# Sign-weight loads moved from the GpSimd queue to the sync queue, and three weight waits moved to their first use

## The edit

The eight loads of the sign weight are issued by the sync engine, behind its first four input loads, and no longer by GpSimd. They keep the single staging buffer and their waits. GpSimd issues the four big weight loads straight after the biases. TensorE waits for wq, wk and wv each ahead of the first projection that reads it, and no longer ahead of its first instruction.

```
@@ @block.sync
                 e.dma_start(out=xt[:, t0 % 4, :], in_=x[s, j*P:(j+1)*P, :]).then_inc(dIn[t0 % 4], 16)
+            for c in range(8):
+                if c >= 1:
+                    e.wait_ge(sSw, c)
+                    e.wait_ge(gStg, 16 * c)
+                e.dma_start(out=stg[:, 0, :], in_=wfT[c*P:(c+1)*P, :]).then_inc(gStg, 16)
             for t in range(NT):
@@ @block.gpsimd
                 e.dma_start(out=bias_dst[:, :], in_=bias_src).then_inc(gBias, 16)
-            for c in range(8):
-                if c >= 1:
-                    e.wait_ge(sSw, c)
-                    e.wait_ge(gStg, 16 * c)
-                e.dma_start(out=stg[:, 0, :], in_=wfT[c*P:(c+1)*P, :]).then_inc(gStg, 16)
             e.dma_start(out=wq[:, :, :], in_=wqT.rearrange("(c p) d -> p c d", p=P)).then_inc(gWq, 16)
@@ @block.tensor
             e.wait_ge(sSw, 8)
-            e.wait_ge(gWq, 16)
-            e.wait_ge(gWk, 16)
-            e.wait_ge(gWv, 16)
             e.wait_ge(gOnes, 1)
...
+                if t == 0:
+                    e.wait_ge(gWq, 16)
                 if t >= 1:
                     e.wait_ge(sVb, t)
                 proj(e, u1fm[:, t % 2, :], wq, pA2[:, :], bqr, tQ,
...
+                if t == 0:
+                    e.wait_ge(gWk, 16)
                 proj(e, u1fm[:, t % 2, :], wk, pA2[:, :], bkr, tK,
                      hw=(vKbQ, 2 * t + 1))
...
+                if t == 0:
+                    e.wait_ge(gWv, 16)
                 proj(e, u1fm[:, t % 2, :], wv, pA2[:, :], bvr, tV,
                      hw=(vKbK, 2 * t + 1))
```

## The program it belongs to

```
def L0_attn(x, Wq, bq, Wk, bk, Wv, bv, Wo, bo):      # 16 heads of 64
    Q = phi(heads(x @ Wq.T + bq)); K = phi(heads(x @ Wk.T + bk)); V = heads(x @ Wv.T + bv)
    # phi(a) = elu(a) + 1
    KV  = einsum('bhnd,bhne->bhde', K, V)
    out = einsum('bhnd,bhde->bhne', Q, KV)
    out = out / (einsum('bhnd,bhd->bhn', Q, K.sum(axis=2))[..., None] + 1e-6)
    return merge_heads(out) @ Wo.T + bo

def L0_ffn(x, weight):
    return einsum('bsi,oi->bso', x, sign(weight))

# x: (32, 2048, 1024) float32, all weights (1024, 1024)
x = x + 0.5 * L0_ffn(layernorm(x), W)
x = x + L0_attn(layernorm(x), ...)
x = x + 0.5 * L0_ffn(layernorm(x), W)
```

## Baseline

| | |
|---|---|
| time, median of 3 runs | 2119.82 us (2118.80 to 2119.94) |
| the profiled execution's own time | 2119.83 us |
| its span, slowest core (core 3) | 2118.2 us (the cores: 2113.0 to 2118.2) |
| mean granted TensorE clock | 0.992 to 0.993 |
| busy, share of the span | TensorE 83%, ScalarE 58%, VectorE 36%, GpSimd 7% |
| start of the first TensorE instruction | 104.07 us |
| ScalarE's eight signs | start 23.06 to 64.30 us |

### Its profile

One profiled execution on the slowest core, in us unless ns is written; L12 is line 12 of the kernel. 1 busy time (PEld: TensorE's weight loads), 2 busy tenths in 40 slices (PEclk: granted clock), 3 DMA queues, 4 the chain that ended last, 5 costly groups with the idle time before them and its releaser, 6 DMA issues.

```text
span 2118.2 us, 33066 instructions; the slowest of 8 cores (2113.0 to 2118.2 us)
## 1 busy us (share of the span) xinstructions
PE 1768.3 (83%) x10784; PEld 793.1 (37%) x10784; DVE 759.6 (36%) x2049; ACT 1233.4 (58%) x2025; POOL 151.7 (7%) x282
## 2 busy tenths in 40 slices
PE   0089989989998998988998998878888888888887
PEld 0033333333333333333333333334444444444443
DVE  2033333333333333333333333134344434434443
ACT  1156776676676677666677677634444444444443
POOL 1000000000000001000000000001110110011010
PEclk9999999999999999999999999989999999999999
DMA  3932222222222223222222222123333333333332
GB/s 99 153 77 86 69 87 89 67 86 87 75 79 87 79 75 117 89 64 86 79 76 87 80 75 77 60 79 125 115 110 125 119 118 113 125 115 110 125 122 78
DMA packets 134630, 199.34 MB, mean 94 GB/s; under 512 B 88384, under 2 KB 88384, under 8 KB 134464
## 3 DMA queue, kind: packets, MB, share of 16 engines
q0 software_dynamic: 34112, 113.27, 16.0%
q1 hardware_dynamic: 100352, 83.96, 13.0%
HBM read 104.87 MB, written 83.89 MB: 89 GB/s over the span
## 4 chain that ended last, share of the span: by engine, by line
PE 53%; ACT 25%; issue 11%; DVE 6%; DMA 4%; ACTq 1%; DVEq 0%; POOL 0%; POOLq 0%
PE pA L463 34%; PE pA L474 12%; DVE y2t L341 4%; ACT u1b L442 3%; PE pA L468 3%; ACT mnb L397 3%; ACT mxb L399 3%; ACT u2b L448 3%; DMA wv<-wvT 2%; PE pA L478 2%; ACT nb L357 2%; ACT eb L398 2%; ACT kbQ L385 2%; PE tpB L453 2%; ACT kbQ L386 1%
## 5 line engine op out<-in xcount | busy, mean ns | idle before, releaser
L474 PE MATMUL pA<-wv,u1fm 128*128 128x512 bf16 x1024 | 245.4, 383 | 96.8 <-ACT kbK L401 96.8
L463 PE MATMUL pA<-sw,u2fm 128*128 128x512 bf16 x1024 | 234.6, 383 | 76.7 <-DVE y2t L341 75.5
L474 PE MATMUL pA<-wk,u1fm 128*128 128x512 bf16 x1024 | 242.4, 379 | 18.3 <-ACT kbQ L385 18.3
L442 ACT ACTIVATE u1b<-y2t 128x1024 bf16<-128x1024 f32 x64 | 67.6, 1057 | 299.6 <-DVE y2t L341 299.6
L463 PE MATMUL pA<-wo,attnfm 128*128 128x512 bf16 x1024 | 234.2, 382 | 5.0 <-DVE y3t L321 1.0
L463 PE MATMUL pA<-sw,u0fm 128*128 128x512 bf16 x1024 | 236.1, 384 | 0.0
L463 PE MATMUL pA<-wq,u1fm 128*128 128x512 bf16 x1024 | 232.1, 380 | 0.0
L474 PEld LDWEIGHTS pA<-wv,u1fm 128*128 128x128 bf16 x1024 | 90.9, 98 | 213.4 <-issue 123.8
L463 PEld LDWEIGHTS pA<-sw,u2fm 128*128 128x128 bf16 x1024 | 96.5, 98 | 194.7 <-issue 90.7
L382 ACT ACTIVATE u2b<-y1t 128x1024 bf16<-128x1024 f32 x63 | 66.6, 1057 | 176.1 <-DVE y1t L281 176.1
L312 DVE TENSOR_TENSOR phiQ<-eb,mxb 128x1024 bf16<-128x1024 bf16 x64 | 44.3, 692 | 344.0 <-ACT mxb L399 344.0
(11 more groups left out here) (120 smaller groups left out, 2421.9 us busy)
## 6 DMA issues: line engine op xcount, KB each, us to landing
xt<-x SPq DMA_DIRECT2D x64, 512.0 KB, 3.8
y1scr<-y1t POOLq DMA_DIRECT2D x64, 512.0 KB, 3.8
y1in<-y1scr POOLq DMA_DIRECT2D x64, 512.0 KB, 3.7
out<-y3t SPq DMA_DIRECT2D x64, 512.0 KB, 2.6
qscr<-qfm POOLq DMA_DIRECT2D x64, 256.0 KB, 3.0
qfin<-qscr POOLq DMA_DIRECT2D x64, 256.0 KB, 3.9
qfm<-phiQ SPq DMA_TRANSPOSE x512, 2.3
stg<-wfT POOLq DMA_DIRECT2D x8, 512.0 KB, 3.9
```

What stands on the lines that cost most here:

```text
L442: e.activation(u1b[:, 0, :], y2t[:, tw % 2, :], AF.Square, accum_out=sq3b[:, :]).then_inc(sSq3, 1)
L463: mm = e.matmul(dst[:, h*512:(h+1)*512], lhs_fm[:, c*P:(c+1)*P], w_sb[:, c, h*512:(h+1)*512], start=(c == 0), stop=(last and c == 7))
L474: mm = e.matmul(dst[:, h*512:(h+1)*512], lhs_fm[:, c*P:(c+1)*P], w_sb[:, c, h*512:(h+1)*512], start=(c == 0), stop=(last and c == 7))
```

## Forecast, written ahead of the run

The prediction took DMA to bound the prologue: wv before, the eighth sign after. Signs done at 64 us put TensorE's start at about 66.5, 37.5 us before 104.1, giving about 2082 us, range 2071 to 2100.

## Measured

The edit saved 0.9% of the run time.

The changed kernel takes 2101.0 us (median of 8 runs, 2099.05 to 2103.12), the kernel before 2119.9 us in the same comparison: ratio 0.991, interval 0.9899 to 0.9921, so 19 us less. Now and then a run of any of the kernels was 6% to 13% slower, with a lower clock on one die; such runs are left out of every time and span given here. The forecast was 2082 us, with 2071 to 2100 as its range.

A forecast was written before the change was run, and what follows sets the result against it.

The forecast's parts named there:

- What bounds the prologue, before and after: Prologue: wv landing at 103.4 us holds TensorE before; after, the eighth sign at 64 us, with TensorE starting about 66.5.
- A head start reaches the end whole: After the prologue both kernels do the same work, so TensorE's 37.5 us earlier start should shorten the whole time equally.
- The price of a small load beside the big ones: Prologue, six later sign-weight loads: 5.4 us each beside the big loads, where a load took about 4.
- The steps around them: Prologue sign chain: second step ends at 21 us, then six steps of 7.1 us each, 43 us, signs done at 64.
- The forecast's own cautious case: Prologue: sign-weight loads take 9.3 us each, as the slowest input load, and the gain is 15 us.
- The way to slower: Prologue: small loads take 14 us, signs end near 115 us, TensorE starts 13 us later, time 2133 us; chance of slower 0.03.

## Review

### Why the prediction was wrong in its size and right in its mechanism

The main cause of the outcome: the change frees TensorE from the wait for wv (103.4 us), but hands its start to a serial chain of eight sign-weight loads, six of which now run beside the big weight loads and take a median of 8.7 us in place of 3.7. That holds TensorE until 85.0 us (104.1 before), for a time of 2101 us. With the big loads held back until the signs were done, each small load behind the first took 3.3 to 4.8 us again and TensorE started at 50.9 us on one core (82.4 on the same core with the loads moved and not held back), so it is the sharing of the DMA engines, and not the other queue, that costs the time.

- **What bounds the prologue, before and after.** The forecast said that wv binds before and the eighth sign after. Right: wv landed at 70.3 us (forecast: near 70), though two errors cancel in that number: wv was issued 2.8 us later than assumed and was held up 7.8 us by the small loads and not 10. TensorE was released by ScalarE's first normalized tile, 2.3 us behind the eighth sign.
- **A head start reaches the end whole.** Right: on average over the cores 19.0 us at the start and 19.3 us in the spans. With two small loads in flight it was 54.6 and 54.2 us. It does not hold for every early start: with the waits moved alone TensorE started 35 us earlier and the spans fell by only 25 us. There, on one core, TensorE waited 6.0 us for wv, and VectorE 13.9 us for the first store, which stood behind the big loads in GpSimd's queue; the mean granted clock was 0.989 in place of 0.992 as well, and no run separates the two.
- **The price of a small load beside the big ones.** This is the step that failed. The forecast put it at 5.4 us where a load had taken about 4, without saying of what the additional 1.4 us consist. The six loads from the third on took 55.3 us on the slowest core where 6 x 5.4 = 32.4 were forecast: 22.9 us too little. The steps around them were a little shorter than assumed (about 1.2 us in place of 1.7 between two loads, and the second sign done at 19.9 in place of 21 us), which gives back some 4 us; together they are, within the forecast's rounding, the 18.5 us between a start at 66.5 and one at 85.0 us.
- **What was missing in that price.** With loads of twice the size, 1 MB took 12.0 us beside the big loads and 5.2 us alone. So the part that grows with the size doubles, from 1.5 to 3.3 us per 512 KB; this alone would have made a load 5.5 us, about the forecast's 5.4. The other part does not hang on the size and grows too, from 2.2 to 5.4 us, and for this the forecast had nothing. The packets show both. While a 1 MB load was moving, the two queues moved 230 packets each in 5.5 us. The Trainium skill, "DMA: Bandwidth & Descriptors", section "Queues, rings and completion order", says that a DMA engine goes round robin between the queues that have work, a packet at a time; the trace agrees, with these 230 and 230 packets. But a 512 KB load moved no packet for the first 3.5 us after its issue, where by itself it moved the first within 1 us. Why its first packet waits so long no run here shows. The delay is waiting and not work of the engines: with two loads in flight the waits overlapped, and the kernel took 2064.4 us (2120.7 for the kernel before, on the same chip).
- **The forecast's own cautious case.** It priced a load at 9.3 us, as the slowest input load, for a gain of 15 us; the six loads took 9.2 us on average. That this row comes so near is luck: the four input loads went out together on one queue, with the DMA engines at 0.71 from 1 to 11 us, and no row of the kernel before shows a small load beside another queue's big ones. With no such row the range had to hold this case, which is 2105 us, and it ended at 2100.
- **Which part of the change did it.** With the loads moved and the waits left in place the kernel was as fast as with both (ratio 0.9925, interval 0.9901 to 0.995, against 0.991). The waits moved alone gave a ratio of 0.9906 (0.9877 to 0.9936), so they too gain as much as the whole change, within the intervals. The two parts do not add: each takes TensorE off the same wait for wv, and then each meets the next limit.
- **The way to slower**, small loads of 14 us beside full engines, did not occur; the longest was 11.5 us, once, for the load issued as the big ones began.

### What to carry to other kernels

A serial chain of small transfers, load, use, load again through one buffer, pays its full latency at every link, and a bulk transfer on another queue stretched every link from 3.7 to 8.7 us here. Price the links by a row in which the other queue is busy too, and not by the idle latency or by doubled bytes alone; where there is no such row, let the range hold the cautious case. Make the chain shorter or keep two links in flight before moving bulk traffic next to it. When an early start frees an engine, look at what the first results must pass on their way out: a store in the queue of the bulk loads waits for all of them.

### What the runs showed of the hardware

- A transfer on the sync queue beside GpSimd's big loads pays 3.3 us per 512 KB, and 1.5 us alone. The queues take turns by the packet: 230 packets each in 5.5 us.
- Such a transfer also takes some 3.2 us more at either size tried (512 KB and 1 MB), and most of that lies ahead of its first packet: none moved for 3.5 us after the issue, where one load by itself moved its first packets within 1 us. With two such loads in flight one landed every 5.7 us, each still taking 8.5 to 11 us.
- Within GpSimd's queue a transfer waits for those ahead of it: a store of 512 KB, 3.9 us at other times, landed 47 us after its issue where the big loads had been held back until the signs were done, and 41 us where the waits alone were moved. VectorE, which had to write that tile again, waited 16.6 and 13.9 us on core 4. With two small loads in flight the store took 25.7 us on the slowest core, and no wait for it shows. In the changed kernel TensorE starts so late that the store meets an empty queue, so a wait that the change might have brought stayed hidden.
